# First stage of a four-layer image network: the 3x3 convolution in f32 on quarters of TensorE's array, in four pieces, with one turning bank

**Profiler page.** The page is one execution under the profiler, slowest core; times in us unless marked ns, Lnnn a source line. Parts: engine busy times, 40 slices in busy tenths (PEclk is TensorE's granted clock), DMA queues, the critical chain, the costliest instruction groups (busy, mean ns, idle before and its releaser), DMA issues. The chain is left out here.

```text
span 4896.6 us, 86666 instructions
## 1 busy us (share of the span) xinstructions
PE 4184.2 (85%) x28487; PEld 2989.4 (61%) x28487; DVE 3828.8 (78%) x7647; ACT 2043.5 (42%) x3732; POOL 2181.1 (45%) x1507
## 2 busy tenths in 40 slices
PE   3699988889899888898699999987888878878885
PEld 2577777777777777777577777763333333433331
DVE  4677777777777787787488888874988988988886
ACT  1444444444444444443144444434434434434441
POOL 2444444443444444444000000002888888888887
PEclk9999999999999999999899999997989989988996
DMA  2002133332222333331344444542343343344332
GB/s 55 14 26 51 35 68 68 68 68 65 43 52 46 68 68 68 68 67 42 87 135 136 136 136 136 137 119 39 58 83 71 57 83 71 57 80 74 57 58 43
DMA packets 623376, 354.24 MB, mean 72 GB/s; under 512 B 555168, under 2 KB 583840, under 8 KB 616736
## 3 DMA queue, kind: packets, MB, share of 16 engines
q1 hardware_dynamic: 510112, 323.92, 26.3%
q0 software_dynamic: 112896, 25.74, 6.1%
HBM read 241.46 MB, written 151.46 MB: 80 GB/s over the span
## 5 line engine op out<-in xcount | busy, mean ns | idle before, releaser
L1682 POOL DMA_INDIRECT y_out<-codes_d,code x768 | 1197.1, 1559 | 276.9 <-issue 182.8
L1116 PE MATMUL psum<-lev_hi,mats 112*112 112x448 f32 x2560 | 791.1, 391 | 32.9 <-DVE lev_lo L1231 28.1
L534 POOL TENSOR_TENSOR prob<-prob,top 98x784 f32<-98x784 f32 x256 | 384.6, 1502 | 728.6 <-DVE top L828 728.6
L1497 PE MATMUL psum<-codes,x_s 64*128 64x512 f32 x1536 | 503.5, 736 | 221.1 <-DVE code L1781 216.4
L1116 PEld LDWEIGHTS psum<-lev_hi,mats 112*112 112x112 f32 x2560 | 450.9, 178 | 147.9 <-issue 33.6
L542 POOL TENSOR_TENSOR prob<-prob,inv 98x784 f32<-98x784 f32 x256 | 381.7, 1512 | 350.4 <-DVE inv L849 350.4
L1781 DVE FIND_INDEX8 code<-best,psum 128x8 uint32<-128x512 f32 x784 | 534.6, 690 | 2.1 <-issue 2.1
L1774 DVE MAX8 best<-psum 128x8 f32<-128x512 f32 x784 | 505.1, 685 | 27.1 <-issue 15.8
L659 PE MATMUL psum<-k_heads,q_diag 128*98 128x196 f32 x2048 | 414.2, 348 | 123.2 <-issue 55.5
L597 ACT ACTIVATE prob_t<-psum 98x392 f32<-98x392 f32 x512 | 227.5, 494 | 674.1 <-PE psum L681 674.0
L1116 PE MATMUL psum<-lev_lo,mats 112*112 112x448 f32 x1280 | 497.9, 389 | 0.0
(11 more groups left out here) (188 smaller groups left out, 8466.6 us busy)
## 6 DMA issues: line engine op xcount, KB each, us to landing
bands_d<-parts_d SPq DMA_DIRECT2D x56, 756.0 KB, 10.7
mats<-bands_d SPq DMA_DIRECT2D x128, 245.0 KB
ctx_d<-ctx_t SPq DMA_DIRECT2D x16, 1792.0 KB, 11.1
x_in<-in_x SPq DMA_DIRECT2D x16, 1568.0 KB, 7.4
resid_d<-x SPq DMA_DIRECT2D x16, 1568.0 KB, 5.9
gated_d<-acc SPq DMA_DIRECT2D x64, 392.0 KB, 2.9
x_in<-resid_d SPq DMA_DIRECT2D x16, 1568.0 KB, 6.8
g_in<-gated_d SPq DMA_DIRECT2D x16, 1568.0 KB, 15.1
```

The source lines that it names most:

```text
L534: pool.tensor_tensor(rows[h], rows[h], top[b][:, cols[h]].unsqueeze(2).broadcast_to([2 * TOK, HSC, TOK]), ALU.subtract).then_inc(less_top, 1)
L1116: ins = pe.matmul(bank[NB * l + h][0:RPW, 0:IH * RP], mats[l][b][:, part, o, :], x, start=(o == 0 and n == 0), stop=(o == NMAT[l] - 1 and ...
L1497: pe.matmul(banks[m], x_s[g % 2][p, k, :], codes[p, :], start=True, stop=False)
L1682: pool.indirect_dma_start(dst, None, codes_d, bass.IndirectOffsetOnAxis(ap=code[j % RING][m][:, 0:1], axis=0), compute_op=ALU.add).then_in ...
```

**Timings so far.**

| | us |
|---|---|
| median of 3 runs | 4899.2 (4898.23 to 4900.01) |
| profiled execution | 4898.32, its span 4896.6 |
| TensorE busy | 4184.2 (85%) |
| VectorE busy | 3828.8 (78%) |
| ScalarE busy | 2043.5 (42%) |
| GpSimd busy | 2181.1 (45%) |

**Reference program.**

```python
x = x + L0(_gn(x))   # 7x7 windows: qkv, softmax(q k^T / 4 + rel_bias) v with 4 heads, proj
x = x + L1(_gn(x))   # conv 3x3 'SAME' (64 -> 64) + bias, then einsum('bhwc,co->bhwo', img, W)
x = x + L2(_gn(x))   # y = x @ Wf + bf -> q, ctx, gates; three depthwise convs on ctx; mix, norm, project
x = x + L3(_gn(x))   # nearest of 512 codes
```

**Change tried.** The convolution input goes, unsplit, in f32 into one padded buffer. Weights are 64 x 64 per tap. A piece is 14 image rows; its two halves of 7 rows and its two images give four 64 x 64 products per tap, one in each quarter of the array, into two banks; in the second bank the images lie swapped. Four pieces a pair run whole in window rows 1, 3, 4 and 6, where seven chunks ran in rows 1 to 6. The context product runs as two products on halves of the array's rows, in four groups of seven (ten groups of at most three before), in the same two banks. The transposed probabilities go through one bank where two were used, and scores and transposes take turns group by group.

```diff
-        w_conv_hi = sb("w_conv_hi", [128, KS * KS, 128], F32R)
-        w_conv_lo = sb("w_conv_lo", [128, KS * KS, 128], F32R)
-        w_ctx = sb("w_ctx", [128, 2 * C + 2 * NG])
+        w_conv = sb("w_conv", [128, KS * KS, C])
+        w_ctx = sb("w_ctx", [128, C + NG])
         w_fq = sb("w_fq", [128, 128])
...
-            x_hi = sb("x_hi", [128, PADW, PADW], F32R, ctx=ph)
-            x_lo = sb("x_lo", [128, PADW, PADW], F32R, ctx=ph)
+            x_pad = sb("x_pad", [128, PADW, PADW], ctx=ph)
+            conv_parts = sb("conv_parts", [128, WPR, 6], ctx=ph)
...
-            FG = 3
-            NFG = -(-RP // FG)
-            CTX_AHEAD = 5
-            CONV_AT = {(1, "A"): 0, (2, "A"): 1, (3, "A"): 2, (4, "A"): 3, (4, "B"): 4, (5, "A"): 5, (6, "A"): 6}
-            NPROD = 3 * KS * KS
-            EARLY = 6
-            SPLIT_AT = {(1, "mid"): (0, 1), (1, "end"): (2,), (2, "mid"): (3,), (3, "mid"): (4,), (4, "mid"): (5,), (5, "mid"): (6,)}
-            qkv_bank, score_bank, tail_bank, turn_bank, head_bank = bank[0:2], bank[2:4], bank[4], bank[5:7], bank[7]
-            ctx_bank = (tail_bank, *turn_bank)
+            FG = 7
+            NFG = RP // FG
+            CTX_AHEAD = 2
+            FC = C + NG
+            NCONV = WPR // 2
+            CONV_AT = {(1, "A"): (0, 0, 9), (3, "A"): (1, 0, 9), (4, "A"): (2, 0, 9), (6, "A"): (3, 0, 9)}
+            qkv_bank, score_bank, tail_bank, turn_bank, head_bank = bank[0:2], bank[2:4], (bank[4], bank[6]), bank[5], bank[7]
...
-                def split_lo(t, pieces):
-                    for c in pieces:
-                        pool.wait_ge(conv_hi, NCH * t + c + 1)
-                        pool.tensor_tensor(chunk_padded(x_lo, c), chunk_in(c), chunk_padded(x_hi, c), ALU.subtract)\
-                            .then_inc(conv_ready, 1)
...
-                                       turn_bank[g % 2][0:2 * TOK, 0:2 * SC], ACT.Copy).then_inc(t_taken, 1)
+                                       turn_bank[0:2 * TOK, 0:2 * SC], ACT.Copy).then_inc(t_taken, 1)
...
-                def split_hi(t, pieces):
-                    for c in pieces:
-                        act.wait_ge(conv_in, NCH * t + c + 1)
-                        act.activation(chunk_padded(x_hi, c), chunk_in(c), ACT.Copy).then_inc(conv_hi, 1)
...
-                        pe.wait_ge(t_taken, 4 * R + g + 1)
+                        pe.wait_ge(t_taken, 4 * R + g + TAKEN0)
                         for e in (0, 1):
                             for hp in (0, 1):
                                 n = 2 * e + hp
-                                ins = pe.transpose(turn_bank[g % 2][0:2 * TOK, 2 * TOK * n:2 * TOK * n + 2 * TOK],
+                                ins = pe.transpose(turn_bank[0:2 * TOK, 2 * TOK * n:2 * TOK * n + 2 * TOK],
                                                    prob[b][:, 2 * g + e, 2 * TOK * hp:2 * TOK * hp + 2 * TOK],
                                                    ident[0:2 * TOK, 0:2 * TOK])
                         ins.then_inc(t_done, 1)
@@ -701,33 +661,41 @@
                     pe.wait_ge(o_taken, R + 1)
                     pe.matmul(head_bank[:, 0:ROWPOS], wproj[:], att[:], start=True, stop=True).then_inc(proj_done, 1)
-                def conv(t, c, lo=0, hi=NPROD):
-                    n = NCH * t + c
+                def conv(t, p, lo=0, hi=KS * KS):
+                    n = NCONV * t + p
                     if lo == 0:
                         pe.wait_ge(conv_ready, n + 1)
-                        if c > 0:
+                        if p > 0:
                             pe.wait_ge(conv_taken, n)
-                    for i in range(lo, hi):
-                        tap, part = divmod(i, 3)
+                        elif not isinstance(t, int) or t > 0:
+                            pe.wait_ge(ctx_taken, NFG * t)
+                        pe.sem_inc(passed, 1)
+                    for tap in range(lo, hi):
                         dy, dx = divmod(tap, KS)
-                        w, src = ((w_conv_hi, x_hi), (w_conv_hi, x_lo), (w_conv_lo, x_hi))[part]
-                        ins = pe.matmul(tail_bank[:, 0:CH], w[:, tap, :],
-                                        src[:, CH_ROWS * c + dy:CH_ROWS * c + dy + CH_ROWS, dx:dx + HW],
-                                        start=(i == 0), stop=(i == NPROD - 1))
-                    if hi == NPROD:
+                        for image in (0, 1):
+                            for block in (0, 1):
+                                p_in = slice(C * image, C * image + C)
+                                half = image ^ block
+                                row = WS * (2 * p + block) + dy
+                                ins = pe.matmul(tail_bank[block][C * half:C * half + C, 0:ROWPOS], w_conv[p_in, tap, :],
+                                                x_pad[p_in, row:row + WS, dx:dx + HW],
+                                                start=(tap == 0), stop=(tap == KS * KS - 1))
+                    if hi == KS * KS:
                         ins.then_inc(conv_done, 1)
                 def context(t, g):
-                    if g >= len(ctx_bank):
-                        pe.wait_ge(ctx_taken, NFG * t + g + 1 - len(ctx_bank))
-                    for j in range(FG * g, min(FG * g + FG, RP)):
+                    if g == 0:
+                        pe.wait_ge(conv_taken, NCONV * (t + 1))
+                    else:
+                        pe.wait_ge(ctx_taken, NFG * t + g)
+                    for j in range(FG * g, FG * g + FG):
                         pe.wait_ge(xn_ready, NCH * t + (RPW * j + RPW - 1) // CH + 1)
-                        ins = pe.matmul(ctx_bank[g % 3][0:RPW, 136 * (j % FG):136 * (j % FG) + 136],
-                                        x_n[:, RPW * j:RPW * j + RPW], w_ctx[:], start=True, stop=True)
+                        pe.sem_inc(passed, 1)
+                        for image in (0, 1):
+                            p = slice(C * image, C * image + C)
+                            ins = pe.matmul(tail_bank[image][0:RPW, FC * (j - FG * g):FC * (j - FG * g) + FC],
+                                            x_n[p, RPW * j:RPW * j + RPW], w_ctx[p, :], start=True, stop=True)
                     ins.then_inc(ctx_done, 1)
                 def pair(t, tail, second_pair=False):
@@ -735,36 +703,23 @@
                     for r in range(WPR):
                         R, b = row_of(t, r), r % 2
                         front, ahead = not (last and r == WPR - 1), not (last and r >= WPR - 2)
-                        if front:
-                            scores(R + 1, (0, 1))
-                        if r == 0 and second_pair:
-                            pe.wait_ge(ctx_taken, NFG * (t - 2) + CTX_AHEAD)
-                        if r == 1 and second_pair:
-                            pe.wait_ge(ctx_taken, NFG * (t - 1))
-                        turn(R, b, (0, 1))
-                        if not (isinstance(R, int) and R == 0):
-                            project(R - 1)
-                        if front:
-                            scores(R + 1, (2, 3))
-                        turn(R, b, (2, 3))
+                        for g in range(4):
+                            if front:
+                                scores(R + 1, (g,))
+                            if g == 2 and not (isinstance(R, int) and R == 0):
+                                project(R - 1)
+                            turn(R, b, (g,))
                         if front:
                             values(R + 1, 1 - b)
                         weigh(R, b)
-                        first, second = (CONV_AT.get((r, place)) if tail else None for place in ("A", "B"))
-                        early = NPROD if second is not None else EARLY
-                        rest = range(CTX_AHEAD, NFG) if r == 0 and second_pair else ()
-                        if first is not None:
-                            conv(t - 1, first, 0, early)
-                        for g in rest[:1]:
+                        if tail and (r, "A") in CONV_AT:
+                            conv(t - 1, *CONV_AT[r, "A"])
+                        for g in range(CTX_AHEAD, NFG) if r == 0 and second_pair else ():
                             context(t - 2, g)
                         if ahead:
                             qk(R + 2, b)
-                        if first is not None and early < NPROD:
-                            conv(t - 1, first, early)
-                        if second is not None:
-                            conv(t - 1, second)
-                        for g in rest[1:]:
-                            context(t - 2, g)
+                        if tail and (r, "B") in CONV_AT:
+                            conv(t - 1, *CONV_AT[r, "B"])
...
-                def conv_input(t, pieces):
-                    for c in pieces:
-                        lo, hi = chunk_rows(c)
-                        v.tensor_scalar(x_n[:, HW * lo:HW * hi], half(x, t, HW * lo, HW * hi), halves[:, 0:1], rstd[:],
```

(142 more changed lines are left out.)

**Outcome.** The edit cost 9.1% of the run time.

The kernel after takes 5345.4 us (median of four runs, 5343.5 to 5351.0), the kernel before, on the same chip, 4898.7 us: ratio 1.0914, 95% interval 1.0895 to 1.0933. That is 447 us more, where 119 us less was predicted.

A forecast was written before the change was run, and what follows sets the result against it. First stage: TensorE bounds rows with a convolution chunk, VectorE mostly the others. 132 us a pair, 7 less, gives 112 us over sixteen pairs, the serial tail about 10: 4899 - 122 = 4777, predicted 4780, range 4670 to 4895.

The forecast's parts named there:

- four 64 x 64 products run side by side: Convolution on array quarters: nine taps at 0.67 to 0.75 us, 6.3 us a piece, 25 us a pair.
- 14 to 15 us (estimate from 8.8 + 6.3): Window row with a piece, four a pair: 8.8 us for everything else of a row, 6.3 us for the piece.
- the other rows as VectorE's: First stage: rows with a convolution chunk are TensorE's, the others mostly VectorE's; VectorE works 107 us of a pair.
- The extra adds of VectorE: VectorE in the first stage: twelve adds of 0.62 us replace seven of 0.68, +2.6 us a pair.
- The serial tail behind the last pair: After the sixteen pairs: loses three round trips and the splitting, about 10 us less.
- The 132 us a pair of the forecast: First stage: four convolution rows of 14 to 15 us and a double row of 20 us gone, 7 us less.
- The way to slower that was named: Quarters overlap only in twos: piece 12 us, convolution row 21 us, about 5150 us; slower overall given chance 0.16.

**Why the prediction was wrong.**

The prediction held that the convolution on quarters of TensorE's array frees 15 us of TensorE in each of the 16 image pairs, of which 7 us a pair shorten the kernel, for 4780 us. The kernel took 5345.4 us, 447 us more than before.

- That four 64 x 64 products run side by side was right. A piece of 36 products took 6.1 us (forecast 6.3); one after another at the 0.67 us of a product of 392 columns they would take 24 us. Four pieces are 24 us of a pair where seven chunks were 40. The Trainium skill, "TensorEngine Tiling (Array Packing)", lists 64 x 64 as four tiles under "Available Configurations"; the 6.1 us agree.
- The step that failed is the sum of a window row with a piece, "14 to 15 us (estimate from 8.8 + 6.3)". It added up TensorE's work as if it ran without holes and never asked what stands behind the q and k products. Those must be taken out by ScalarE, six activations, before the next row's scores can start. Before the change 21 of a chunk's 27 products, 4.4 us, ran meanwhile. The change puts a piece whole ahead of q and k, so TensorE sits idle 3.84 us. The row with a piece from 1495.62 to 1516.47 us took 20.9 us, 5.8 more than 8.8 + 6.3. Of these 3.84 are the idle gap. Another 1.9 lie between the row's scores and its piece (9.3 us where it was 7.4); with the gaps filled by idle products this stretch took 7.8 us, so some 1.5 us of it are lower clock (an estimate).
- **This order is the main cause.** Idle time of TensorE behind q and k grew from 0.8 to 25.9 us a pair, of 29 us that a pair got longer. With two taps ahead of q and k and seven behind, and nothing else changed, the kernel after took 5100.5 us, 245 us less; with only the order of the change put into the kernel before, that one went from 4899.3 to 5261.7 us, 362 us more.
- The second part was the same hole in the rows that lost their convolution work. Seven chunks covered six window rows, four pieces cover four. The forecast counted the other rows as VectorE's and took fewer convolution rows for a gain. Spreading two of the pieces over two rows each gave another 94 us (5006.8 us).
- The clock was not in the forecast at all. The granted clock in the stage fell from 0.95 to 0.83, with gaps in 32 of 38 rows, and score products behind a gap often ran at half pace, 1.2 and not 2.4 GHz. Five products without use in the gap made the kernel 146 us faster (5199.5 us), at a granted clock of 0.92 to 0.94. So TensorE's busy time stayed at 124.6 us a pair though the convolution lost 16. How these 146 us add up with the gains from order was not tried: closing the gap in four rows brought the clock only to 0.85, and the shorter wait alone, 238 us, accounts for nearly all of that run's 245.
- The forecast priced one bank for the transposed probabilities, with scores and transposes interleaved, a little too low: about 1 us more in each row that VectorE bounds, 4 us a pair, 64 us in all. Alone in the kernel before, the two together cost 95 us, 6 us a pair.
- For the context product 3 us a pair were forecast, for its banks being used one group at a time. The old context product, put back on top of the repaired order, gave 50 us, 3.1 us a pair. The size agrees, but that edit also put back full-array products and groups of three, so the banks' own share is not shown.
- The extra adds of VectorE, +2.6 us a pair, came as forecast (27.4 / 5.75 = 4.8 us before, (22.5 + 11.3) / 4.75 = 7.1 after) but did not show in the total: it worked 618.35 / 5.75 = 107.5 us a pair before and 506.26 / 4.75 = 106.6 after. Its writes of the window inputs (xw), 16 a pair, went from 652 to 476 ns each, which alone is 2.8 us a pair less. Why they did was not tried.
- The serial tail behind the last pair, forecast about 10 us shorter for three fewer round trips and no splitting, took 67.7 us where it had been 68.6. Its four pieces ran partly at the half clock (up to 9.1 us each), and the last context groups stood 2 us apart, waiting for VectorE.
- The 132 us a pair of the forecast are not written out row by row, so how its other terms entered that sum cannot be followed.
- The way to slower that was named, quarters that overlap only in twos, is not what happened.

With order, spread and contexts repaired, the kernel took 4957.3 us. The 58 us left are less than the 95 that one turning bank with interleaving cost alone, so the quarters may give some 37 us back; that is a difference of runs on two kernels and not a run of its own. The steps were measured in one order, each on top of the last, and need not add up in another.

**What to carry to other kernels.**

In an engine's fixed order, work is also cover: before making a block cheaper or moving it, look at which product of the same engine another engine must take out meanwhile, and leave enough behind it (here 3.84 us of products behind q and k, in every row). Add up a row as the chain product, evacuation, product, and not as busy time; where the block shrinks, split it over the rows that need cover rather than gather it in few. A hole in TensorE can also cost the clock of what follows it, so price it from rows at the lower clock.

**What the runs showed of the hardware.**

- Products that do no useful work made a kernel 146 us faster; the granted clock of the stage went from 0.83 to 0.92 and 0.94.
- The context product on two halves of the array's rows gained TensorE little. The lines are these, after and then before. After, all records ran at the half clock; before, the first twelve of the eighteen did and the last six ran at full clock:

```profile
1398.49 2.89 PE L697 MATMUL psum<-w_ctx,x_n 64*112 64x68 f32 x28
```

```profile
1470.03 3.65 PE L729 MATMUL psum<-w_ctx,x_n 128*112 128x136 f32 x18
```

Two records make a f32 product. Before, at the half clock, records start 0.227 us apart, 0.45 us for a position group of one product of 136 columns and 128 rows. After, the records of the two products of 68 columns, one on each half, start 0.007 us apart, so they run side by side, but the next ones follow only 0.187 us behind them: 0.37 us for a position group. At full clock it is 0.23 us before and 0.20 after (the latter in the kernel with five idle products in each gap). Half the columns side by side would be half the time if the column count alone set it; it was a sixth less. The weight loads may be what such short products pay for (medians of their records 303 ns after and 177 before, over both levels of the clock); that was not tried.
